# A decoder layer on one core: the rotary jobs' second set of normalised rows in a step of its own

**Trace summary.** One profiled execution on the slowest core, in us unless ns is written; L12 is line 12 of the kernel. 1 busy time (PEld: TensorE's weight loads), 2 busy tenths in 40 slices (PEclk: granted clock), 3 DMA queues, 4 the chain that ended last, 5 costly groups with the idle time before them and its releaser, 6 DMA issues. The chain is left out here.

```text
span 775.1 us, 26457 instructions
## 1 busy us (share of the span) xinstructions
PE 633.1 (82%) x10869; PEld 453.5 (59%) x10869; DVE 501.8 (65%) x1131; ACT 393.4 (51%) x831; POOL 270.5 (35%) x391
## 2 busy tenths in 40 slices
PE   3899999999899889989987797952359988898840
PEld 1466666665565555555554554641359988888840
DVE  5578886767676775867666575846926655454537
ACT  4455565655455545563544425433527765565525
POOL 6001010202111321412304232220857777777750
PEclk9899999999999999999999999995559999999985
DMA  4407201000000010111100100100041111111129
GB/s 114 119 17 234 53 21 26 17 26 17 16 26 17 15 53 3 26 43 27 43 17 7 38 16 16 58 37 20 2 142 47 56 52 53 52 52 54 52 74 296
DMA packets 36774, 39.75 MB, mean 51 GB/s; under 512 B 11792, under 2 KB 26960, under 8 KB 36528
## 3 DMA queue, kind: packets, MB, share of 16 engines
q1 hardware_dynamic: 32112, 28.74, 12.1%
q0 software_dynamic: 4544, 9.32, 4.2%
HBM read 20.80 MB, written 10.94 MB: 41 GB/s over the span
## 5 line engine op out<-in xcount | busy, mean ns | idle before, releaser
L1071 ACT ACTIVATE probsT<-ring 128x512 f32<-128x512 f32 x192 | 103.7, 591 | 124.7 <-PE ring L1020 124.6
L1191 DVE TENSOR_REDUCE rmax<-ps_s 128x16 f32<-128x1024 f32 x96 | 116.8, 1217 | 61.5 <-PE ps_s L1008 61.5
L1195 DVE TENSOR_TENSOR shifted<-ps_s,rmax 128x1024 f32<-128x1024 f32 x96 | 117.6, 1225 | 9.9
L657 PE MATMUL ps_s<-room 128*128 128x128 f32 x852 | 109.4, 279 | 0.0
L1020 PE MATMUL ring<-const,shifted 128*128 128x128 f32 x768 | 106.9, 283 | 0.8 <-DVE att L1206 0.8
L657 PEld LDWEIGHTS ps_s<-room 128*128 128x128 f32 x852 | 103.1, 196 | 0.0
L1008 PE MATMUL ps_s<-room,qT 64*64 64x512 f32 x768 | 101.5, 603 | 0.0
L1036 PEld LDWEIGHTS ring<-vbd,probsT 128*32 128x32 f32 x6144 | 63.0, 111 | 52.4 <-issue 46.6
L735 DVE SCALAR_TENSOR_TENSOR room<-room,ps_s 128x384 f32<-128x384 f32 x71 | 39.3, 554 | 81.0 <-ACT room L707 81.0
L1020 PEld LDWEIGHTS ring<-const,shifted 128*128 128x128 f32 x768 | 84.2, 143 | 4.2 <-DVE shifted L1195 0.9
L602 POOL DMA_INDIRECT room<-hn_dram,gather_rows x71 | 68.8, 969 | 28.9 <-issue 20.4
(11 more groups left out here) (172 smaller groups left out, 919.7 us busy)
## 6 DMA issues: line engine op xcount, KB each, us to landing
room<-kS SPq DMA_DIRECT2D x192, 32.0 KB, 1.9
room<-y_dram SPq DMA_DIRECT2D x16, 256.0 KB, 6.0
room<-in_x SPq DMA_DIRECT2D x8, 256.0 KB, 3.5
hn_dram<-hn SPq DMA_DIRECT2D x8, 256.0 KB, 2.3
base_dram<-base SPq DMA_DIRECT2D x8, 256.0 KB, 2.4
room<-base_dram SPq DMA_DIRECT2D x1, 2048.0 KB, 8.0
out<-room SPq DMA_DIRECT2D x8, 256.0 KB, 4.5
cin<-in_ctx SPq DMA_DIRECT2D x8, 192.0 KB, 3.4
```

What stands on the lines that cost most here:

```text
L657: last = mm(bank[r][:, k * P:(k + 1) * P], w, xbT[r], start=True, stop=True)
L1071: nc.scalar.activation(probsT[p % 2][:, 4 * g:4 * g + 4, :], ring[u.bank][:].rearrange("p (k c) -> p k c", c=P), ACT.Exp, scale=SCALE)\
L1191: V.reduce_max(rmax[p % 2][:], ps_s[p % 2][:], AX.X).then_inc(rmax_ready, 1)
L1195: V.tensor_tensor(shifted[p % 2][:], ps_s[p % 2][:], rmax[p % 2][:].unsqueeze(2).broadcast_to([P, HEADS, SEQ]), ALU.subtract)\
```

**Timings so far.**

- time, median of 3 runs: 782.73 us (779.57 to 784.61)
- the profiled execution: 776.94 us, span 775.1 us
- PE busy: 633.1 us (82%)
- DVE busy: 501.8 us (65%)
- ACT busy: 393.4 us (51%)
- POOL busy: 270.5 us (35%)

**Task.**

```python
x = x + self_attention(_layernorm(x), ...)                 # kind SELF
x = x + cross_attention_and_ff(_layernorm(x), ctx, ...)    # kind CROSS
x = x + ffn(_layernorm(x), ...)                            # kind ROTARY, then the experts

def ffn(x, wq, wk, wv, wo, w_router, wg, wu, wd, g1, g2):
    h = x + _attention(_rmsnorm(x, g1), wq, wk, wv, wo)    # 16 heads of width 8, rotary, causal
    y = h + _moe(_rmsnorm(h, g2), w_router, wg, wu, wd)
    return y
```

**Modification.**

`fres` is no longer written in the step `ap`, but in a new step `ap3`, in the fourth slot, place 1, of the same job two before. `ap` now writes `xh` alone and then increments `normed`. A new semaphore `third_rows` orders `fres` before the residual sum on VectorE, and the factors `rstd` and `shift` on GpSimd after their last reader. The expert stage, which the change's short description names too, is the same on both sides of the diff.

```diff
-        ROTARY: (((), ("st",)), (("ap",), ()), (("xT",), ("k",)), (("kr",), ()))},
+        ROTARY: (((), ("st",)), (("ap",), ()), (("xT",), ("k",)), (("kr",), ("ap3",)))},
...
-NOT_ON_PE = ("st", "ap", "st2", "ap2")
+NOT_ON_PE = ("st", "ap", "ap3", "st2", "ap2")
...
+THIRDS = {m: 0 for m in range(-1, len(NORMS) + 1)}
+for (name, n), m in NORMS.items():
+    if name == "st" and KIND_OF[n] == ROTARY:
+        THIRDS[m] = TILE_OF[n] + 1
...
+    third_rows = sem("third_rows")
...
             act.wait_ge(factors_ready, m)
             r = m % 2
-            if kind == ROTARY:
-                for s in range(SUB):
-                    nc.scalar.activation(xh[:, s, :], xs[t][:, s, :], ACT.Identity,
-                                         bias=shift[r][:, 1, s:s + 1], scale=rboth[r][:, s:s + 1])
             for s in range(SUB):
-                dst = fres[t % 4] if kind == ROTARY else xh
-                last = nc.scalar.activation(dst[:, s, :], xs[t][:, s, :], ACT.Identity,
+                bias = shift[r][:, 1 if kind == ROTARY else 0, s:s + 1]
+                scale = (rboth if kind == ROTARY else rstd)[r][:, s:s + 1]
+                last = nc.scalar.activation(xh[:, s, :], xs[t][:, s, :], ACT.Identity, bias=bias, scale=scale)
+            last.then_inc(normed, 1)
+
+        def apply_third(n):
+
+            m, t = NORMS["st", n], TILE_OF[n]
+            r = m % 2
+            for s in range(SUB):
+                last = nc.scalar.activation(fres[t % 4][:, s, :], xs[t][:, s, :], ACT.Identity,
                                             bias=shift[r][:, 0, s:s + 1], scale=rstd[r][:, s:s + 1])
-            last.then_inc(normed, 1)
+            last.then_inc(third_rows, 1)
...
+            elif name == "ap3":
+                apply_third(n)
...
                 elif name == "wo" and kind == ROTARY:
                     wait(dve, base_ready, t)
+                    dve.wait_ge(third_rows, t + 1)
...
             wait(pool, normed, m - 2)
+            wait(pool, third_rows, THIRDS[m - 2])
```

More of the change, by code:

```diff
@@ L1113, in use @@
                 apply_rms(n)
-            if name in ("st", "ap", "st2", "ap2", "wo", "ff", "lg", "qr", "kr") or (kind == ROTARY and name in ("q", "k")):
+            elif name == "ap3":
+                apply_third(n)
+            if name in ("st", "ap", "ap3", "st2", "ap2", "wo", "ff", "lg", "qr", "kr") or (kind == ROTARY and name in ("q", "k")):
                 return
```

**After the run.** Change in run time: -2.4%.

The changed kernel takes 764.16 us, median of 4 runs (762.42 to 765.07), the kernel before 783.23 us beside it (779.57 to 784.61): ratio 0.976, 95% interval 0.972 to 0.980. It is faster by 2.4%, about 19 us. The profiled executions lie closer together, with spans of 775.1 and 760.6 us, 14.5 us apart. The kernel before scatters more from one execution to the next: 35 of them, taken beside the later runs, took 777.3 to 785.8 us, mean 781.4, and all eight of the changed kernel 762.4 to 765.5, mean 764.3. (One more execution of the kernel before, at a mean granted clock of 0.81, took 802.7 us and is left out.)

The account below looks back on a forecast made before the run. It took the kernel to be bound, where the change acts, by the order of work inside a slot, on TensorE. 7 x 1.35 + 0.4 = 9.9 us off 782.7 gives 772.8; with some taken back, 773.5 us, range 769 to 779.

Parts of the forecast that it names:

- Ahead of what the tiles stood: ScalarE, rotary job's slot: four of eight tiles, 1.63 us, stand ahead of the exponentials TensorE waits for; about 1.5 us removed.
- What binds after the move: Same slot: the subtraction, ending at 415.35, holds the score transposes; 1.3 to 1.5 us won in seven slots, 0.4 in one.
- TensorE's clock: TensorE's clock rate during the jobs: the prediction has no term for it in its 9.9 us sum.
- The return two slots on: ScalarE, behind the fourth slot's exponentials: the moved 1.63 us fits into 1.94 us of idle time, and TensorE does not wait.
- VectorE's chain: Slots after: may take back some of the gain; with the moved tiles, at worst 786 us; slower by over 1% 0.04.
- Which execution the sum was read from: The whole kernel: slot gains read from timeline rows, their 9.9 us sum subtracted from 782.7 us to give 772.8.

**Why the prediction missed its range.**

The prediction was 773.5 us with a range of 769 to 779; the measured time is 764.16. The direction was right, and the gain was twice the 9 to 10 us forecast. The main cause of the measured outcome: on ScalarE, in each of the eight slots in which a rotary job's normalised rows are written (rotary slots), four tiles for the residual sum stood ahead of the slot's exponentials. TensorE needs the bank that the first exponential empties, and then the exponentials themselves, and idled for them. Moving the tiles wins 1.54 us in each slot, 12.3 us in all. The rest of the gain goes with TensorE's clock, some 3 us by the estimate below.

- **Ahead of what the tiles stood: right.** The prediction named the exponentials, not the signal on xh, as what TensorE waited for. With only the signal moved ahead of the four tiles the kernel took 782.9 us beside 781.0 of before (ratio 1.001): nothing. With two of the four tiles moved it took 772.4 us, and each slot won half.
- **What binds after the move: wrong.** This is the first step that failed, and it mis-sized the only term of the sum. The prediction said that the subtraction of the slot, ending at 415.35, "now binds" the score transposes, and cut the gain to about 1.35 us in seven slots and to 0.4 us in the eighth. The transposes read the scores that were subtracted a slot earlier. In the changed kernel they began at 257.21 us, while the slot's own subtraction began at 257.22 and ended at 258.45. So all eight slots win the whole shift: 12.3 us in place of 9.9. This step alone doesn't carry the time out of the range, since 782.7 less 12.3 is 770.4.
- **TensorE's clock: left out of the sum.** This is the second step that failed, a term put at nothing. With the 3.3 us that go with the clock by the estimate below, 770.4 becomes 767.1, below the range. The profile of before shows three stretches at half clock (1.2 of 2.4 GHz) behind stalls of rotary slots, which cost 1.6, 1.0 and 1.0 us; the changed kernel's shows one, of 1.4 us, elsewhere. That is 2.2 us in these two executions. The Trainium skill, TensorE: Matmul & The Clock Gate, section "HAM oscillation — how this bites in real kernels", tells of a kernel in which the wait for the next operand lets the clock gate throttle TensorE again and again. The rows here agree in so far as 1.9 to 2.6 us of idle time came before the three stretches; the waits here are for ScalarE, and there for a DMA. The same stall was followed by half clock in one execution and not in another.
- **The return two slots on: right in its outcome, read at the wrong row.** The prediction took 1.94 us of idle time as the room for the 1.63 us. That row stands behind the next pair of exponentials; where the tiles went, ScalarE had been idle for 2.79 us. With the tiles not written at all the kernel took 765.7 us, beside 765.2 of the changed kernel: they are hidden. With the same tiles right behind the slot's exponentials it took 777.4 us, since a copy to SBUF, for which TensorE then waits, stands behind them. The distance matters. The 0.7 us that the prediction let VectorE's chain take back were not: where no clock changed, what a rotary slot had won was still there at the next one.
- **Which execution the sum was read from.** The profiled execution of before took 776.94 us, 6 us under the median from which the sum was subtracted. Its waits and clock are those of one of the quicker executions.

**What the clock is worth over many executions.** The mean granted clock is on record for every execution. Among the 35 of the kernel before, one with a mean clock higher by 0.001 took 0.52 us less (a line through the 35; the correlation is -0.79). The estimate in this table is 781.4 us, less what the trace wins by order, less 0.52 us for each 0.001 by which the mean clock lies above 0.9301:

| kernel | executions | mean clock | won by order, us | estimate, us | mean time, us |
|---|---|---|---|---|---|
| before | 35 | 0.9301 | 0 | 781.4 | 781.4 |
| before, the signal alone moved ahead of the tiles | 10 | 0.9306 | 0 | 781.2 | 782.4 |
| before, four of the stalls filled with a repeated product | 12 | 0.9321 | 0 | 780.4 | 780.5 |
| tiles right behind the same slot's exponentials | 10 | 0.9377 | 1.1 | 776.4 | 777.0 |
| two of the four tiles moved | 6 | 0.9367 | 6.2 | 771.8 | 773.2 |
| the change | 8 | 0.9364 | 12.3 | 765.8 | 764.3 |
| tiles not written | 4 | 0.9362 | 12.3 | 765.9 | 765.0 |

Order and clock together come within 1.5 us of every mean. For the change they are 12.3 and 3.3 us of the 17.1 us between the means. The fourth row tells most: it wins only 1.1 us by order, yet its clock is higher and its time 4.4 us shorter.

What stays open: the remaining 1.5 us of the 17.1, which no trace shows. The first comparison gave 19.1 us between medians of four, and its four executions of before lay about 1 us above the mean of the 35. The four kernels in which TensorE's wait ahead of the exponentials is shorter have a mean clock of 0.936 to 0.938, the three in which all or some of the waits are as they were 0.930 to 0.932; so shortening the waits goes with a higher clock. That the clock then shortens the time by just this much is a correlation, and no run changed the clock alone. Filling four of the stalls with repeated products moved the time by a ratio of 0.9985, interval 0.996 to 1.001, which settles nothing. Single profiles don't settle it either: with the tiles not written, one had three half-clock stretches, like that of before, but behind other waits.

**What to carry to other kernels.**

On an engine that runs in program order, look at what stands behind an instruction, not only at who reads its result: eight times 1.5 us of ScalarE work that nobody needed for a long time held up the exponentials of the slot, and an earlier signal alone won nothing (ratio 1.001). Put such work where the trace shows an idle time longer than it, and check the instructions that follow there too; here the distance made the difference between a ratio of 0.994 (tiles right behind the exponentials) and one of 0.977 (two slots on). Before writing that another engine now binds, check in the program which slot's data the waiting instruction reads: in a pipelined walk two rows that stand side by side in the timeline may belong to different slots.

**What the runs showed of the hardware.**

TensorE's clock fell to half behind idle times of only 1.9 to 2.8 us, in a stage (190 to 520 us of the kernel before) in which it was busy for 285.8 of 330 us. It didn't fall each time: the first rotary slot, with 1.92 and 1.93 us of idle time, stayed at full clock in the kernel before and went to half in the kernel with only the signal moved, where eight transposes took 1.77 us in place of 1.09.

It fell behind shorter idle times too. In this stage TensorE has three waits of 1.40 to 1.41 us ahead of a product of the rotary jobs, with the tiles ahead and with the tiles moved. In the changed kernel the clock fell behind the third of them, from 470 us on, in both of its profiles, and so it did with the tiles right behind the same slot's exponentials (from 484 us). With the tiles not written it fell behind all three, from 273, 423 and 471 us. In the profiles of the kernel before and with two tiles moved it fell behind none. Why there and not elsewhere, no run shows.

Executions of one kernel differ along with the clock: 35 of the kernel before spread over 8.4 us, and a mean clock higher by 0.001 went with 0.52 us less. Eight of the changed kernel spread over 3.1 us, and not all of that is the clock: its two profiled executions have the same stretch at half clock in the jobs and are 3.0 us apart, of which 2.4 us arise behind the start of the routing's products.
